# Turning the first half of the next batch's normed heads, its evictions and the two peels behind it one unit later in a hand-ordered attention and MoE kernel

## The chip, the cores and the metric

The kernel runs on one core of one Trainium2 chip. The metric is the device time of one execution in microseconds (us): the median of three runs, and beside it one execution that the hardware profiler recorded. All work is in float32, with the scores in bfloat16 parts.

## The reference

The input is x of 8 batches by 512 tokens by 128 features. Cut to what matters, with `rms` and `ln` for the two norms:

```python
xn = rms(ln(x)) * ln1_w                      # per token
q, k, v = xn @ Wq, xn @ Wk, xn @ Wv          # 16 heads of 8 features
q, k = q / |q|, k / |k|                      # per head ("normed heads")
attn = softmax((q @ k.T + bias[bucket(pos)]) * scale, causal)
y = (attn @ v) @ Wo + ln(x)
a = relu(rms(y) @ W1) @ W2 + y
x = x + ln(a)
# then a mixture of experts: 8 experts, the best 2 of each token
x = x + ln(moe(ln(x)))
```

## The kernel before

The work is written out by hand for the five engines. Each engine has its own program, and semaphores join them. The attention runs as a loop over 8 bodies, one for a batch (`b` from 0 to 7), of 20 units each (`n` from 0 to 19): 4 groups of 4 heads by 5 units of scores. In each unit TensorE (PE) multiplies keys by queries into one of two score banks (`SC`, line 730 to 740), ScalarE (ACT) takes the exponential of that bank (line 1019), VectorE (DVE) and GpSimd (POOL) multiply it by a table of the position bias (lines 447, 454, 455, 1367), and PE later multiplies the result by the values into the bank `OA` (line 748; `pv01`, `pv23` and `pv4` are its three parts for a group).

Beside the units of batch `b` each body does three other things, a piece at a time: the tail of batch `b-1` (out projection, feed-forward, norms, with the turnings `yt` and `zt`, the products `wo`, `h0` to `h3` and `ffn` in the two banks `M1`), the routing of batch `b-2` (`rx`, `logits`, and in odd bodies `count`), and the preparation of batch `b+1` in the bank `M0`. When a piece is issued stands in tables by engine, `PE_AT`, `ACT_AT`, `DVE_AT` and `POOL_AT`: the number is the unit behind whose scores (on PE) or whose exponential (on ACT) the piece stands in that engine's queue. Within a unit PE's order is: scores, `pv23` or `pv4`, turnings and peels into `M0`, then the pieces in `M1`. ACT's order is: the exponential, then the evictions of `M0`, then those of `M1`.

The piece that the change touches is the turning of queries (`m` = 0) and keys (`m` = 1) of batch `b+1`, which splits them into three bfloat16 parts:

- `pre_turn` (line 675), called here turn0 for `m` = 0: PE turns the normed heads into `M0`, after `qk_norm` from DVE (line 1354).
- `first_part` (line 1085) and `second_part` (line 1089), on ACT: each copies `M0` to the array `PP` in bfloat16.
- `peel` (line 714), on PE: it takes the part just copied from `M0`, so that the next part is what is left. peel00 waits for `first_part`, peel01 for `second_part`.
- `third_part` (line 1093), on ACT, copies what is left and gives `M0` free. The DMA that sends the parts of `m` = 0 to memory and the second turning (`m` = 1, unit 8) wait for that.

Beside it stand, in the same units: `yt` (line 643) waits for `YN` from DVE (line 1384), ACT evicts it to `YT` in its unit 4 (line 1106), `wo` (line 813) reads `YT` in unit 6, DVE adds and stores `Y` (line 1390), `zt` (line 643) turns `Y` in unit 7, ACT evicts it to `ZT` in its unit 7, and `h0` (line 822) reads `ZT` in unit 8. In bodies 0 to 6 there is a next batch to turn; body 7 has none. Body 0 has no tail of an earlier batch, but makes the last pieces of the bias table in its units 6 and 7 (lines 690, 703, evicted by line 1135).

Of the kernel before, what the change touches and what calls it, by code (L numbers as in the profile page):

```python
# [39 lines left out]

PE_AT = (dict(val=1, turn0=4, turn1=8, xt=-5, qk0=-4, qk1=-2, rx=3, logits=4, vsum=1, o0=3, o1=3, yt=5, wo=6, zt=7, h0=8, h1=9, h2=10, h3=10, ffn_a=12, ffn=13, count=6, peel00=5, peel01=6, peel10=9, peel11=10),
    dict(rx=0, logits=1, vsum=0, count=3, o0=1, o1=2, yt=3, wo=5, zt=6, h0=7, h1=7, h2=7, h3=7, ffn_a=8, ffn=8))
ACT_AT = (dict(val=2, seed=1, xt=-6, qk0=-5, qk1=-2, out0=12, out1=1, rx=2, rexp=6, yt=4, ysq=12, zt=7, h0=8, h1=9, h2=10, h3=10, xb2=3, part0=4, half0=4, last0=6, part1=8, half1=9, last1=10, xar=-7, xa=1),
    dict(out1=0, rx=0, xb2=2, rexp=3, yt=4, zt=6, ysq=6, h0=6, h1=6, h2=7, h3=7, xa=3))
DVE_AT = (dict(norm0=-3, norm1=1, norm2=1, lg=2, top2=3, top2b=3, vsum=0, o0=1, o1=1, wo=4, ffn=13, astat=13, place=5, place2=6, tab0=6, tab1=6, tab2=9, ln=16, xstat=16, xb=19),
    dict(lg=1, top2=1, top2b=2, vsum=0, place=3, place2=3, tab0=4, tab1=17, tab2=21, o0=1, o1=2, wo=5, ffn=8, astat=9, ln=12, xstat=13, xb=15))
# [23 lines left out]
def block_kernel(nc, x_d, ln1_d, wq_d, wk_d, wv_d, rel_d, scale_d, wo_d, ln2_d, w1_d, w2_d,  # L72
# [30 lines left out]
    with ExitStack() as ctx:  # L103
# [242 lines left out]
        def uses(body):  # L346

            return sorted((k for k in M1_USES if (body % 2 and 3 <= body <= NB + 1 if k == "count" else
                                                  2 <= body <= NB + 1 if k in ROUTE_USES else 1 <= body <= NB)),
                          key=PE_AT[body >= NB].get)  # L350

# [132 lines left out]
        def positions(b):  # L484

            return range(NU if b < NB else STEPS if b == NB else EARLY - STEPS)
# [145 lines left out]
        def _(pe):  # L632
# [23 lines left out]
            def pre_qk(b, i):  # L656
                take0(b, 1 + i)
                if b == 0 and i == 0:
                    pe.wait_ge(wq_rdy, 1)
                for k in range(2):  # L660
                    t = 2 * i + k
                    mm = pe.matmul(M0[:, 2 * D * k:2 * D * (k + 1)], XART[:, P * t:P * (t + 1)], WQKV[:, 0:2 * D], start=True, stop=True)
                mm.then_inc(m0_full, 1)
# [282 lines left out]
            pre_qk(1, 1)  # L946
            PRE = PE_AT[0]
            for b in range(NB + 2):
                at = PE_AT[b >= NB]
                for n in positions(b):  # L950
# [60 lines left out]
        def _(act):  # L1011
# [124 lines left out]

            PRE = ACT_AT[0]
            act.preload_act_table_set("natural_log_exp_and_others")
# [22 lines left out]
            for b in range(NB + 2):  # L1161
                at = ACT_AT[b >= NB]
                for n in positions(b):
# [739 lines left out]
```

## Time and profile before

| what | us |
|---|---|
| median of 3 runs | 599.91 |
| lowest and highest of them | 597.42, 601.9 |
| the profiled execution | 604.16 |
| its span, first to last instruction | 602.4 |

In rows of the timeline the columns are: start, duration, engine, line, operation, what is written and from what, shapes, how many instructions are merged in the row, and in square brackets the idle time of the engine before them with what ended it. Rows of PE that overlap are a pipeline: the distance between two starts is what an instruction takes of the engine. A few records of PE are missing; peel00's are among them.

### The profile page before, as it was taken

What the parts mean: (1) busy time and instruction counts of PE and PEld (TensorE: products, weight loads), DVE (VectorE), ACT (ScalarE), POOL (GpSimd) and SP (SyncE); (2) the same over time, 40 slices, a digit from 0 to 9 for tenths busy, and PEclk for the clock granted to TensorE, in tenths of its full rate; (3) what the DMA queues carried; (4) which work ended last, traced back from release to release, by engine and by line L of the source; (5) the groups of instructions that cost most, each with busy time, mean ns of one, the idle gap of its engine ahead of it and who ended that gap; (6) DMA issues with size and microseconds to landing.
All of it is one profiled execution on the core that took longest, in us unless ns stands there. A gap on an engine that the chain in (4) does not pass through costs nothing.

```text
span 602.4 us, 14609 instructions
## 1 busy us (share of the span) xinstructions
PE 533.3 (89%) x4952; PEld 395.1 (66%) x4969; DVE 384.1 (64%) x1095; ACT 395.5 (66%) x880; POOL 353.6 (59%) x449
## 2 busy tenths in 40 slices
PE   7999899999899799988998899989877599999991
PEld 5655456456456455644664666979877599999960
DVE  6834574966975947997848868527653256555347
ACT  3488988978878789769788686544432245545525
POOL 6104536645547797258787158476678755555645
PEclk9999999999989999999899999999998799999996
DMA  7345423203214222222734512221222203321174
GB/s 191 78 139 146 127 84 107 80 28 106 81 46 117 93 94 92 70 96 87 173 126 132 125 49 56 59 59 42 64 67 62 64 27 81 92 62 37 33 284 139
DMA packets 47016, 55.62 MB, mean 92 GB/s; under 512 B 7376, under 2 KB 41056, under 8 KB 44784
## 3 DMA queue, kind: packets, MB, share of 16 engines
q1 hardware_dynamic: 42624, 45.76, 26.6%
q0 software_dynamic: 4320, 8.92, 4.5%
q8 instruction: 42, 0.69, 0.5%
q14 instruction: 30, 0.25, 0.2%
HBM read 36.27 MB, written 18.92 MB: 92 GB/s over the span
## 4 chain that ended last, share of the span: by engine, by line
PE 50%; DVE 22%; ACT 10%; issue 6%; POOL 4%; another core or an unknown queue 3%; DMA 3%; DVEq 0%; SPq 0%; ACTq 0%; POOLq 0%
PE SC L871 12%; PE OA L748 7%; PE OA L881 6%; PE M L822 4%; PE M L786 3%; ACT arena L1019 2%; PE SC L730 2%; PE SC L734 2%; DVE SS L1334 2%; DVE arena L1354 2%; POOL RZ L1770 1%; DVE arena L454 1%; DVE arena L455 1%; PE M L643 1%
## 5 line engine op out<-in xcount | busy, mean ns | idle before, releaser
L1019 ACT ACTIVATE arena<-SC 128x1024 f32<-128x1024 f32 x160 | 162.1, 1038 | 19.8 <-PE SC L735 18.8
L871 PE MATMUL SC<-arena 128*128 128x128 f32 (+1 forms) x852 | 108.8, 279 | 0.0
L871 PEld LDWEIGHTS SC<-arena 128*128 128x128 f32 (+1 forms) x852 | 101.6, 187 | 0.4 <-issue 0.3
L1786 POOL DMA_INDIRECT slots<-XBA,IDX x64 | 73.0, 1140 | 37.6 <-DVE IDX L1459 20.8
L748 PE MATMUL OA<-arena 128*32 128x256 f32 (+1 forms) x1536 | 86.7, 351 | 6.2 <-DVE arena L455 4.9
L1507 DVE TENSOR_TENSOR arena<-arena,SC 128x256 f32<-128x256 f32 (+1 forms) x142 | 43.6, 348 | 69.1 <-issue 23.4
L881 PE MATMUL OA<-arena 128*128 (+1 forms) x426 | 63.3, 286 | 16.1 <-DVE arena L1507 10.1
L881 PEld LDWEIGHTS OA<-arena 128*128 128x128 f32 (+1 forms) x426 | 55.6, 199 | 18.8 <-issue 18.8
L748 PEld LDWEIGHTS OA<-arena 128*32 128x32 f32 x1536 | 40.3, 110 | 39.6 <-issue 16.6
L454 POOL TENSOR_TENSOR arena<-arena 128x512 f32<-128x512 f32 x32 | 41.8, 1308 | 41.3 <-ACT arena L1019 41.1
L1797 POOL DMA_INDIRECT ytok<-YSA,XGA x39 | 38.7, 993 | 38.8 <-ACT YSA L1122 32.8
L447 POOL TENSOR_TENSOR arena<-arena 128x512 f32<-128x512 f32 x23 | 31.8, 1384 | 42.7 <-ACT arena L1019 42.4
L1116 ACT ACTIVATE arena<-SC 128x256 f32<-128x256 f32 (+1 forms) x142 | 38.8, 327 | 26.4 <-PE SC L871 25.4
L1367 DVE TENSOR_TENSOR arena<-arena 128x1024 f32<-128x1024 f32 x32 | 40.7, 1271 | 18.4 <-ACT arena L1019 18.4
L1515 DVE COPY arena<-arena 128x704 f32 x71 | 38.3, 540 | 16.2 <-issue 13.1
L1797 POOL DMA_INDIRECT ytok<-arena x32 | 32.5, 1014 | 25.4 <-ACT arena L1122 22.3
L447 DVE TENSOR_TENSOR arena<-arena 128x512 f32<-128x512 f32 x41 | 36.9, 903 | 12.7 <-ACT arena L1019 12.7
L454 DVE TENSOR_TENSOR arena<-arena 128x512 f32<-128x512 f32 x32 | 28.3, 885 | 22.6 <-ACT arena L1019 22.5
L730 PE MATMUL SC<-arena 72*128 72x512 bf16 x128 | 38.4, 381 | 3.7 <-ACT arena L1019 2.6
L734 PE MATMUL SC<-arena 72*128 72x384 bf16 x128 | 35.5, 332 | 0.9 <-ACT arena L1019 0.2
L1122 ACT ACTIVATE YSA<-OA,XGA 128x128 f32<-128x128 f32 x39 | 14.4, 369 | 32.8 <-PE OA L881 21.3
L822 PE MATMUL M<-ZT,W 128*128 128x512 f32 x64 | 31.9, 602 | 2.9 <-ACT H1T L1106 2.0
(244 smaller groups left out, 1076.9 us busy)
## 6 DMA issues: line engine op xcount, KB each, us to landing
arena<-parts SPq DMA_DIRECT2D x90, 192.0 KB
parts<-arena SPq DMA_DIRECT2D x16, 384.0 KB
arena<-ytok SPq DMA_DIRECT2D x8, 512.0 KB, 6.4
XGA<-slots SPq DMA_DIRECT2D x39, 65.0 KB
arena<-slots SPq DMA_DIRECT2D x32, 65.0 KB
X<-in_L_attn_x SPq DMA_DIRECT2D x4, 512.0 KB, 5.7
out<-X SPq DMA_DIRECT2D x8, 256.0 KB, 2.5
arena<-parts SPq DMA_DIRECT2D x12, 96.0 KB
```

The costliest lines, as they stand in the source:

```text
L447: return eng.tensor_tensor(v, v, tab, ALU.mult)
L454: return [eng.tensor_tensor(a, a, TAB[:, h0:h0 + 3:2, P:3 * P], ALU.mult), eng.tensor_tensor(z, z, TAB[:, h0:h0 + 3:2, P:2 * P], ALU.mult)]
L730: mm = pe.matmul(s[:, 512 * i:512 * i + 512], KS[0:ROWS, h, 0:P], QS[0:ROWS, h, :], start=True, stop=True)
L734: pe.matmul(s[:, 512 * i:512 * i + 384], KS[0:ROWS, h, P:2 * P], QS[0:ROWS, h, P:4 * P], start=True, stop=True)
L748: mm = pe.matmul(OA[32 * j:32 * j + 32, q0:q0 + n], vals[:, t, 32 * h:32 * h + 32], probs(j), start=first, stop=last, skip_group_check=True)
L822: mm = pe.matmul(M1[:, :], W1[:, P * c:P * (c + 1)], ZT[:, :], start=True, stop=True)
L871: mm = pe.matmul(SC[0:n, r % 2, 512 * m + P * c:512 * m + P * (c + 1)], WSEL[s % 4][:, I * m + i0:I * m + i0 + n], XGT[r % 2], start=True, ...
L881: mm = pe.matmul(OA[:, 0:P], HTB[r % 2][0:n, P * c:P * (c + 1)], WALL[0:n, bass.ds(off + 2 * I + P * c, P)], start=c == 0, stop=c == NIC - 1)
L1019: act.activation(EB[u], SC[:, n % 2, :], ACT.Exp).then_inc(exp_done, 1)
L1507: ins = dve.tensor_tensor(HTB[r % 2][0:k, c0:c1], SGB[r % 2][0:k, c0:c1], SC[0:k, r % 2, 512 + c0:512 + c1], ALU.mult)
L1786: pool.indirect_dma_start(out=slots_d.ap(), out_offset=bass.IndirectOffsetOnAxis(ap=IDX[b // 2 % 2][:, k, T * r + t:T * r + t + 1], axis=0 ...
L1797: pool.indirect_dma_start(out=ytok_d.ap(), out_offset=bass.IndirectOffsetOnAxis(ap=XG[r][:, D + 1:D + 2].bitcast(I32), axis=0), in_=YS[r], ...
```

## The change

Six numbers of the two tables are raised by one: on PE turn0, peel00 and peel01, on ACT the first, second and third copies of `m` = 0.

```diff
-PE_AT = (dict(..., turn0=4, ..., peel00=5, peel01=6, ...),
+PE_AT = (dict(..., turn0=5, ..., peel00=6, peel01=7, ...),
-ACT_AT = (dict(..., part0=4, half0=4, last0=6, ...),
+ACT_AT = (dict(..., part0=5, half0=5, last0=7, ...),
```

PE's queue in units 4 and 5 of body 4, the difference with the semaphores that each row waits for (748 is `pv01`, 675 turn0, 832 `logits`, 730 the scores of unit 5, 714 peel00, 643 `yt`):

```order
 L748 MATMUL OA<-arena 32x256 [waits v2f_rdy,m0_free,o_out,mul_pool,mul_dve]
 L748 MATMUL OA<-arena 32x256 x7
+L832 MATMUL M<-RT,XBT 128x8 [waits m1_free0,m1_free1]
+L832 MATMUL M<-RT,XBT 128x8 x3
+L730 MATMUL SC<-arena 128x512 [waits exp_done]
+L730 MATMUL SC<-arena 128x512
 L675 MATMUL M<-IDN,arena 128x128 [waits qk_norm,m0_free]
 L675 MATMUL M<-IDN,arena 128x128 x3
...
-L714 MATMUL M<-arena,NIB 128x512 [waits part1_rdy]
 L643 MATMUL M<-IDN,YN 128x128 [waits yn_rdy,m1_free0]
 L643 MATMUL M<-IDN,YN 128x128 x3
```

The logits and the scores of unit 5 now stand ahead of turn0, and no peel stands between turn0 and `yt`.

PE's queue in unit 6 of the same body, behind `pv23` (748) and ahead of `wo` (813):

```order
 L748 MATMUL OA<-arena 32x256 x3
 L748 MATMUL OA<-arena 32x128 x8
-L714 MATMUL M<-arena,NIB 128x512 [waits part2_rdy]
+L714 MATMUL M<-arena,NIB 128x512 [waits part1_rdy]
 L813 MATMUL M<-WO,YT 128x128 [waits m1_free0,m1_free1]
 L813 MATMUL M<-WO,YT 128x128 x3
```

peel00 has taken the place of peel01 there; peel01 has gone to unit 7, behind `pv4` and ahead of `zt`.

ACT's queue in units 4 to 7 of body 4, before (1019 are the exponentials of units 4, 5 and 6, and 7; 1085, 1089 and 1093 the three copies):

```order
L1019 ACTIVATE arena<-SC 128x1024 [waits pv_done,qk_done]
L1085 ACTIVATE arena<-M 128x512 [waits parts_out0,m0_full]
L1089 ACTIVATE arena<-M 128x512 [waits rest_full]
L1106 ACTIVATE YT<-M 128x512 [waits m1_full1]
L1019 ACTIVATE arena<-SC 128x1024 [waits pv_done,qk_done] x2
L1093 ACTIVATE arena<-M 128x512 [waits rest_full]
L1019 ACTIVATE arena<-SC 128x1024 [waits pv_done,qk_done]
L1106 ACTIVATE ZT<-M 128x512 [waits m1_full1]
```

and the same units after the change:

```order
L1019 ACTIVATE arena<-SC 128x1024
L1106 ACTIVATE YT<-M 128x512
L1019 ACTIVATE arena<-SC 128x1024
L1085 ACTIVATE arena<-M 128x512
L1089 ACTIVATE arena<-M 128x512
L1019 ACTIVATE arena<-SC 128x1024 x2
L1093 ACTIVATE arena<-M 128x512
L1106 ACTIVATE ZT<-M 128x512
```

The first two copies have moved from ahead of the eviction `YT` to behind the exponential of unit 5, and the third from behind the exponential of unit 6 to behind that of unit 7, directly ahead of the eviction `ZT`.

## Rows read from the trace of the kernel before

**Rows 1.** Page, part 1: busy time of PE, share, instructions.

```profile
PE 533.3 (89%) x4952; PEld 395.1 (66%) x4969; DVE 384.1 (64%) x1095; ACT 395.5 (66%) x880; POOL 353.6 (59%) x449
```

**Rows 2.** Groups by line, ACT: busy, mean ns, idle before with releasers.

```profile
L1089 ACT ACTIVATE arena<-M 128x512 bf16<-128x512 f32 x16 | 9.6, 600 | 9.0 <-remote 8.9
L1085 ACT ACTIVATE arena<-M 128x512 bf16<-128x512 f32 x16 | 9.6, 599 | 6.0 <-PE M L675 6.0
```

**Rows 3.** Timeline of PE, body 4, units 4 to 8.

```profile
208.46 0.66 PE L675 MATMUL M<-IDN,arena 128*128 128x128 f32 x4
...
210.41 0.60 PE L643 MATMUL M<-IDN,YN 128*128 128x128 f32 x4
...
211.37 1.08 PE L748 MATMUL OA<-arena 128*32 128x256 f32 x24
212.38 0.39 PE L714 MATMUL M<-arena,NIB 128*128 128x512 bf16 x1
212.60 1.05 PE L813 MATMUL M<-WO,YT 128*128 128x128 f32 x8
...
214.03 0.64 PE L748 MATMUL OA<-arena 128*32 128x256 f32 x8
214.60 0.66 PE L643 MATMUL M<-IDN,Y 128*128 128x128 f32 x4
...
216.03 1.10 PE L822 MATMUL M<-ZT,W 128*128 128x512 f32 x2
```

**Rows 4.** Timeline of ACT, body 4, units 4 to 7.

```profile
209.15 0.60 ACT L1085 ACTIVATE arena<-M 128x512 bf16<-128x512 f32 x1 [0.42 <-PE M L675]
210.61 0.60 ACT L1089 ACTIVATE arena<-M 128x512 bf16<-128x512 f32 x1 [0.86 <-remote]
211.10 0.59 ACT L1106 ACTIVATE YT<-M 128x512 f32<-128x512 f32 x1
211.58 1.95 ACT L1019 ACTIVATE arena<-SC 128x1024 f32<-128x1024 f32 x2
213.39 0.63 ACT L1093 ACTIVATE arena<-M 128x512 bf16<-128x512 f32 x1
...
215.29 0.60 ACT L1106 ACTIVATE ZT<-M 128x512 f32<-128x512 f32 x1
```

**Rows 5.** Timelines of DVE, PE and ACT, body 1, units 4 to 7.

```profile
82.17 0.74 DVE L1384 COPY YN<-VROW 1x128 f32<-1x128 f32 x1
83.06 0.63 PE L643 MATMUL M<-IDN,YN 128*128 128x128 f32 x4 [1.04 <-DVE YN L1384]
83.72 0.60 ACT L1106 ACTIVATE YT<-M 128x512 f32<-128x512 f32 x1 [0.43 <-PE M L643]
...
87.97 0.60 ACT L1106 ACTIVATE ZT<-M 128x512 f32<-128x512 f32 x1
```

**Rows 6.** Timelines of PE, DVE and ACT, body 2, units 4 to 7.

```profile
121.24 0.63 PE L675 MATMUL M<-IDN,arena 128*128 128x128 f32 x4 [0.82 <-DVE arena L1354]
...
122.71 0.21 DVE L1384 COPY YN<-VROW 1x128 f32<-1x128 f32 x1
...
128.39 0.60 ACT L1106 ACTIVATE ZT<-M 128x512 f32<-128x512 f32 x1
```

**Rows 7.** Timelines of ACT and PE, body 0, units 4 to 6.

```profile
49.78 0.60 ACT L1089 ACTIVATE arena<-M 128x512 bf16<-128x512 f32 x1 [0.48 <-remote]
...
50.35 1.05 PE L703 MATMUL M<-H1T 128*32 128x256 f32 x24
```

**Rows 8.** Timeline of PE, body 3 (unit 6) and body 5 (unit 12).

```profile
167.61 0.41 PE L835 MATMUL M<-MM,TRI 128*128 128x64 f32 x2 [0.44 <-DVE MM L1431]
...
266.70 1.77 PE L748 MATMUL OA<-arena 128*32 128x256 f32 x32 [1.10 <-DVE arena L455]
```

**Rows 9.** Busy time by stretch, body 3, units 7 and 8: engines, PEclk, DMA.

```profile
170.00:172.00 2.00, 2.00 (x14) 1.00 (x13) 1.86 (x10) 1.02 (x1) 0.00 (x0) 0.50 0.00 0
```

**Rows 10.** Timeline of ACT, body 4, unit 12.

```profile
225.17 1.02 ACT L1019 ACTIVATE arena<-SC 128x1024 f32<-128x1024 f32 x1 [1.48 <-PE SC L735]
```

More of the change, by code:

```diff
@@ L37 @@
 RSQRT_SEED = float(0x5F3759DF)
-PE_AT = (dict(val=1, turn0=4, turn1=8, xt=-5, qk0=-4, qk1=-2, rx=3, logits=4, vsum=1, o0=3, o1=3, yt=5, wo=6, zt=7, h0=8, h1=9, h2=10, h3=10, ffn_a=12, ffn=13, count=6, peel00=5, peel01=6, peel10=9, peel11=10),
+PE_AT = (dict(val=1, turn0=5, turn1=8, xt=-5, qk0=-4, qk1=-2, rx=3, logits=4, vsum=1, o0=3, o1=3, yt=5, wo=6, zt=7, h0=8, h1=9, h2=10, h3=10, ffn_a=12, ffn=13, count=6, peel00=6, peel01=7, peel10=9, peel11=10),
     dict(rx=0, logits=1, vsum=0, count=3, o0=1, o1=2, yt=3, wo=5, zt=6, h0=7, h1=7, h2=7, h3=7, ffn_a=8, ffn=8))
-ACT_AT = (dict(val=2, seed=1, xt=-6, qk0=-5, qk1=-2, out0=12, out1=1, rx=2, rexp=6, yt=4, ysq=12, zt=7, h0=8, h1=9, h2=10, h3=10, xb2=3, part0=4, half0=4, last0=6, part1=8, half1=9, last1=10, xar=-7, xa=1),
+ACT_AT = (dict(val=2, seed=1, xt=-6, qk0=-5, qk1=-2, out0=12, out1=1, rx=2, rexp=6, yt=4, ysq=12, zt=7, h0=8, h1=9, h2=10, h3=10, xb2=3, part0=5, half0=5, last0=7, part1=8, half1=9, last1=10, xar=-7, xa=1),
     dict(out1=0, rx=0, xb2=2, rexp=3, yt=4, zt=6, ysq=6, h0=6, h1=6, h2=7, h3=7, xa=3))
```

## The prediction

> **What bounds the kernel now.** I read the page's busy shares first, then the groups by line for the waits in front of the moved pieces, and then the timelines of PE and ACT through units 4 to 8 of each of the seven bodies with a next batch. PE is busy for 89% of the span [rows 1]. The groups show what the change aims at: ACT stands 6.0 us ahead of its 16 first copies, all of it for the turning, and 9.0 us ahead of its 16 second copies, which wait for a peel ("remote") [rows 2]. Of these sums the 7 pieces of the first half that move hold something over half.
>
> The timelines show what lies behind those waits. In body 4 (body 6 repeats it with the same waits of 0.42 and 0.86) PE has no gap from turn0 to h0: yt, scores, pv23, peel01, wo, pv4, zt and h0 follow each other [rows 3]. There ACT waits for PE, and its waits cost nothing. What ends last is a chain: yt, eviction YT, wo, DVE's Y, zt, eviction ZT, h0. The ZT eviction is over at 215.29 + 0.60 = 215.89, and h0 starts at 216.03 [rows 3, 4]. In body 1 PE stands 1.04 ahead of yt, until DVE's YN is there [rows 5]; in body 2 it stands 0.82 ahead of turn0, for DVE's normed heads [rows 6].
>
> **What the change does, part by part.** No instruction is added or removed. Three things move.
>
> (1) Turn0 behind the scores of unit 5. Where the normed heads are late, PE no longer stands: 0.82 in body 2 goes, and about as much in body 3, which looks the same. That is no gain by itself, since yt then waits for YN. In body 2 YN ends at 122.71 + 0.21 = 122.92 whatever PE does, and in body 1 yt starts 0.15 after YN's end (82.91, 83.06) [rows 5, 6]. So yt starts at 123.07 at the earliest.
>
> (2) The first two copies from ahead of YT to behind the exponential of unit 5. ACT then meets yt with nothing to do, and the time that it spends waiting there was the time in which it made the two copies. They now stand between YT and ZT, in the chain that ends last.
>
> (3) peel00 behind pv23. In body 4 yt loses the peel ahead of it (212.60 - 212.38 = 0.22) and starts at 210.19, ends at 210.79, and YT starts 0.03 later, as the first copy does behind turn0 (208.46 + 0.66, then 209.15), at 210.82 [rows 3, 4].
>
> The length from the start of YT to the start of ZT on ACT is the term that carries the sum. By the distances of body 4: YT 0.48, the exponential of unit 5 0.91 (half of 213.39 - 211.58), the first copy 0.60 to its end, 0.03 to peel00, its 0.39, 0.03 to the second copy, that copy 0.49 (211.10 - 210.61), two exponentials of 0.91 each, the third copy 0.49. Together 5.24, against 4.19 (215.29 - 211.10) before [rows 3, 4]. PE keeps up with this: pv23 is done at 212.16, so it stands some 0.6 for the first copy ahead of peel00, a wait that it doesn't have now; wo follows at about 213.0, zt ends near 215.9, before ZT can start.
>
> Body by body, as the start of ZT and so of h0:
> - Bodies 4 and 6: 210.82 + 5.24 = 216.06 against 215.29: +0.77 each.
> - Body 1: YT can't come earlier than 83.72, since yt waits for YN. 83.72 + 5.24 = 88.96 against 87.97 [rows 5]: +0.99.
> - Body 2: yt 123.07, done 123.67, YT 123.70, ZT 128.94 against 128.39 [rows 6]: +0.55.
> - Body 3: PE stands 0.44 ahead of its count for DVE's routing [rows 8], which the change doesn't touch. The later wo lies in that wait; only peel01's 0.22 is new behind it, up to double that at the lower clock that stands there [rows 9]: +0.3.
> - Body 5: by the same terms about +0.6 at ZT, but in unit 12 PE stands 1.10 for DVE's product (line 455) [rows 8]. DVE is late there by its own routing work, so the shift lies inside that wait: 0.
> - Body 0 has no yt. peel00 goes behind the table pieces of unit 6 (1.05) and pv23 (about 1.0), so the second copy moves from 49.78 to about 52.0 [rows 3, 7]. The exponential of unit 5 (0.91) is now done ahead of it, which leaves 1.3 at unit 6, and PE, which no longer stands for the first copy ahead of its scores, gives back some 0.5 by unit 8: between 0 and +1.3. I take +0.8, which this working comes to.
>
> Sum: 0.8 + 0.99 + 0.55 + 0.3 + 0.77 + 0 + 0.77 = 4.2.
>
> The third copy one unit later frees M0 later, so the second turning could wait in unit 8. It comes right ahead of ZT on ACT, 0.49 before it, and h0 waits for ZT anyway: nothing more. The DMA of the first half's parts starts later by about a unit; the rows it feeds are first read in the next body, ten to twenty microseconds on, so that is covered; without that cover the next body's first scores would move by the same 1 to 2 us. No queue of SP or POOL changes its order. POOL's product for unit 6 starts about 1 us later, and its reader pv01 of unit 9 moves by nearly as much.
>
> Behind h0 each engine waits for another, so I carry the shift to the body's end, except in body 5. The bounds: 0.6 more if body 5 hides nothing and 0.2 if body 3 pays the double, +5.0; and if bodies 3, 4 and 6 hide theirs, +2.3.
>
> Against the profiled execution of 604.16 this gives 608.4. That execution stands 0.7% over the median of the runs, 599.91; 4.2 of 600 is the same within 0.03, so the forecast is 599.91 + 4.2 = 604.1.
>
> **The rivals.**
>
> *Hidden behind later waits.* In unit 12 of body 4 ACT stands 1.48 for scores [rows 10], longer than the scores' own records explain, and bodies 3 and 6 have such waits too. If something that doesn't move sets these, 3, 4 and 6 lose their 1.8, and the time is 602.3; if the same holds in the first bodies, 600. Against it: in bodies 1 and 2 the same wait ends with the scores' end.
>
> *Not slower, a gain.* The waits for the normed heads go (0.82 and about 0.8), and the second copy's wait is hidden. This decides at pv23: if the first copy is over before pv23 ends, peel00 doesn't wait and the copies cost ACT nothing that PE needs. In body 4 it misses by 0.6 (212.8 against 212.16) [rows 3, 4]. If the exponential of unit 5 ran that much earlier, only the 1.6 of gain is left: 598.3. The outer bound of this side is all 15 us of ACT's waits [rows 2], of which at most the first half's is in play; I give that no weight, since PE has no gap there in bodies 4 and 6.
>
> *The clock falls.* In body 3 the granted clock is 0.50 from 170 to 172 [rows 9], which is the level of 1.2 GHz, behind a stretch in which PE stood 0.44 and then ran many small products. The change puts a stand of 0.6 ahead of peel00 in nearly every body. PE was busy through all 2.00 us of that stretch and at half the clock did half the work, so a fall like it costs 1.0 us; one more in each of seven bodies makes 7, and 611. The Trainium skill ("TensorE: Matmul & The Clock Gate", "A second HAM failure mode: psum-queue depth-cycling") says that TensorE's clock swings between its two levels where the engine idles often for short times between its groups of matmuls. The trace speaks against it here: PE stood 1.04 in body 1 and 0.82 in body 2 [rows 5, 6], and zt and h0 behind them run at the quick level.
>
> **How the numbers follow.** The forecast 0.58, hidden 0.2, gain 0.1, clock 0.12. About 1% is what a measurement of this kernel can tell from no change, that is 6 us. The forecast's own range is 602.2 to 604.9, and 600 to 607 with the spread of the runs (4.5 between lowest and highest). The range that takes in the gain and part of the clock is 598.3 to 608.5. Slower by over 1% (over 605.9): all of the clock's cases and a seventh of the forecast's, 0.2. Faster by over 1%: under half of the gain's, 0.04. Within 1%: 0.76.
>
> **What would show it.** Right: ACT stands about 2 us ahead of YT in bodies 4 and 6 and has no copy there; the second copy follows the first after about 0.45 of waiting; YT to ZT takes about 5.2; PE stands about 0.6 ahead of peel00 and h0 starts 0.05 to 0.2 behind ZT's end; body 5's wait of 1.10 shrinks to about 0.5; body 7 is as long as before. Wrong: YT to ZT stays near 4.2, h0 keeps its distance from pv01 in each body, or the granted clock falls in bodies where it is 1.00 now.

## The result and the profile after

The changed kernel takes 607.8 us (median of 10 runs, 603.85 to 611.06) against 599.46 for the kernel before (10 runs beside them, 597.42 to 603.3). The ratio is 1.0126, with a 95% interval of 1.009 to 1.0162: slower by about 7.5 us (8.3 between the two medians). The forecast was 4.2 slower, and a time of 604.1. The measured time lies above the forecast's own range of 602.2 to 604.9, also above 607, where the spread of the runs ended it, and only inside the wide range up to 608.5, which takes in a part of the falls of the clock. The profiled execution took 605.92, its span is 604.2.

In the body that the forecast was worked out on, body 4, nearly everything is where it was put. This is PE's timeline of the changed kernel there, units 4 to 8 (it answers to [rows 3]):

```profile
213.75 0.59 PE L730 MATMUL SC<-arena 72*128 72x512 bf16 x2
214.18 0.60 PE L675 MATMUL M<-IDN,arena 128*128 128x128 f32 x4
214.61 0.60 PE L643 MATMUL M<-IDN,YN 128*128 128x128 f32 x4
...
215.58 1.08 PE L748 MATMUL OA<-arena 128*32 128x256 f32 x24
217.53 1.05 PE L813 MATMUL M<-WO,YT 128*128 128x128 f32 x8 [0.88 <-ACT arena L1085]
...
221.29 1.10 PE L822 MATMUL M<-ZT,W 128*128 128x512 f32 x2
```

And ACT's there (it answers to [rows 4]):

```profile
215.25 0.60 ACT L1106 ACTIVATE YT<-M 128x512 f32<-128x512 f32 x1 [2.15 <-PE M L643]
215.74 1.02 ACT L1019 ACTIVATE arena<-SC 128x1024 f32<-128x1024 f32 x1
216.65 0.60 ACT L1085 ACTIVATE arena<-M 128x512 bf16<-128x512 f32 x1
217.73 0.60 ACT L1089 ACTIVATE arena<-M 128x512 bf16<-128x512 f32 x1 [0.48 <-remote]
...
220.51 0.63 ACT L1106 ACTIVATE ZT<-M 128x512 f32<-128x512 f32 x1
```

YT to ZT is 220.51 - 215.25 = 5.26 (5.24 was worked out), ACT stands 2.15 ahead of YT (about 2), the second copy waits 0.48 (about 0.45), and h0 starts 0.15 behind ZT's end. The 0.88 ahead of wo holds peel00 too, whose record is missing: less its 0.22 the stand is 0.66 (some 0.6 was expected). The clock is 1.00 around it.

What had not been seen stands in body 2. PE of the changed kernel there (it answers to [rows 6]):

```profile
121.72 1.07 PE L748 MATMUL OA<-arena 128*32 128x256 f32 x16
124.29 1.06 PE L832 MATMUL M<-RT,XBT 128*128 128x8 f32 x8 [1.50 <-DVE YN L1378]
125.20 0.59 PE L730 MATMUL SC<-arena 72*128 72x512 bf16 x2
125.63 0.60 PE L675 MATMUL M<-IDN,arena 128*128 128x128 f32 x4
126.07 0.91 PE L643 MATMUL M<-IDN,YN 128*128 128x128 f32 x4
126.77 1.06 PE L730 MATMUL SC<-arena 72*128 72x512 bf16 x2
127.76 1.94 PE L748 MATMUL OA<-arena 128*32 128x256 f32 x24
```

DVE beside it:

```profile
120.92 2.52 DVE L1354 TENSOR_TENSOR arena<-arena,RSQ 128x256 f32<-128x256 f32 x4
...
123.74 0.49 DVE L1378 TENSOR_TENSOR YN<-M,RD 128x128 f32<-128x128 f32 x2
...
124.53 0.49 DVE L1378 TENSOR_TENSOR YN<-M,RD 128x128 f32<-128x128 f32 x2
125.05 0.21 DVE L1384 COPY YN<-VROW 1x128 f32<-1x128 f32 x1
```

The logits (line 832) are now first behind pv01, and wait 1.50 for a bank of M1 that DVE drains (line 1378). Before, turn0 stood 0.82 in that place, and the logits' row behind it shows no wait:

```profile
121.94 1.06 PE L832 MATMUL M<-RT,XBT 128*128 128x8 f32 x8
```

Still the logits start at the same point of the body in both kernels, 7.94 behind the start of XA before (121.94 - 114.00; XA is explained at the table below) and 7.96 after (124.29 - 116.33), each time about 0.05 behind the end of DVE's first drain (121.40 + 0.49, and 123.74 + 0.49). PE used to turn the heads while it waited for that drain. Now it turns them behind the logits. Logits, scores and turn0 then follow in PE's queue, so yt starts at 126.07, where YN is ready at 125.05 + 0.21 = 125.26. In body 3 the same wait is 1.47. The groups by line of the changed kernel show both new waits at once:

```profile
L832 PE MATMUL M<-RT,XBT 128*128 128x8 f32 x64 | 8.8, 265 | 3.4 <-DVE YN L1378 3.0 <-ACT XBT L1106 0.5
L813 PE MATMUL M<-WO,YT 128*128 128x128 f32 x64 | 8.5, 276 | 4.0 <-ACT arena L1085 3.5 <-issue 0.5
```

Behind the logits the clock falls: the scores of unit 6 take 1.06 and pv23 1.94, where body 4 has 0.60 and 1.08. By windows of 2 us (the granted clock is the third number from the end):

```profile
124.00:126.00 2.00, 1.71 (x14) 1.52 (x15) 1.93 (x8) 0.00 (x0) 0.02 (x1) 1.00 0.00 0
126.00:128.00 2.00, 2.00 (x13) 1.06 (x14) 1.43 (x3) 0.98 (x2) 0.00 (x0) 0.55 0.03 8
128.00:130.00 2.00, 1.84 (x26) 1.14 (x20) 0.00 (x0) 1.02 (x2) 0.00 (x0) 0.59 0.00 0
130.00:132.00 2.00, 2.00 (x21) 1.30 (x21) 1.05 (x2) 1.94 (x3) 0.35 (x1) 1.00 0.00 0
```

In body 0 the third copy has a price. The second turning waits for it:

```profile
56.49 0.66 PE L675 MATMUL M<-IDN,arena 128*128 128x128 f32 x4 [1.14 <-ACT arena L1093]
```

### The profile page after: what moved, and what is told of

Its sections match the earlier page's. It is cut to its first block, busy times and chain, and to the rows that moved or that the text cites. A ratio compares the mean times of both kernels' runs of the same rounds, so it can differ in the third digit from the quotient of the medians.

```text
span 604.2 us, 14610 instructions
## 1 busy us (share of the span) xinstructions
PE 531.3 (88%) x4953; PEld 393.9 (65%) x4969; DVE 389.8 (65%) x1095; ACT 393.6 (65%) x880; POOL 355.3 (59%) x449
## 4 chain that ended last, share of the span: by engine, by line
PE 50%; DVE 22%; ACT 10%; issue 7%; POOL 4%; another core or an unknown queue 3%; DMA 3%; DVEq 1%; SPq 0%; ACTq 0%; POOLq 0%
PE SC L871 11%; PE OA L748 7%; PE OA L881 6%; PE M L822 4%; PE M L786 3%; ACT arena L1019 3%; PE SC L730 2%; DVE SS L1334 2%; PE SC L734 2%; DVE arena L1354 2%; POOL RZ L1770 1%; PE M L643 1%; DVE arena L455 1%; DVE arena L454 1%
## 5 line engine op out<-in xcount | busy, mean ns | idle before, releaser
L881 PE MATMUL OA<-arena 128*128 (+1 forms) x426 | 61.3, 281 | 14.8 <-issue 7.7
L881 PEld LDWEIGHTS OA<-arena 128*128 128x128 f32 (+1 forms) x426 | 54.1, 194 | 17.3 <-issue 17.3
L454 POOL TENSOR_TENSOR arena<-arena 128x512 f32<-128x512 f32 x32 | 41.8, 1307 | 38.1 <-ACT arena L1019 37.9
L447 POOL TENSOR_TENSOR arena<-arena 128x512 f32<-128x512 f32 x23 | 33.6, 1460 | 51.1 <-ACT arena L1019 50.9
L1367 DVE TENSOR_TENSOR arena<-arena 128x1024 f32<-128x1024 f32 x32 | 42.5, 1328 | 17.0 <-ACT arena L1019 10.4
L454 DVE TENSOR_TENSOR arena<-arena 128x512 f32<-128x512 f32 x32 | 32.5, 1016 | 22.8 <-ACT arena L1019 22.6
L447 DVE TENSOR_TENSOR arena<-arena 128x512 f32<-128x512 f32 x41 | 36.8, 902 | 9.8 <-ACT arena L1019 9.7
L730 PE MATMUL SC<-arena 72*128 72x512 bf16 x128 | 39.7, 392 | 3.5 <-ACT arena L1019 2.2
```

Source lines behind the costliest of these rows:

```text
L447: return eng.tensor_tensor(v, v, tab, ALU.mult)
L454: return [eng.tensor_tensor(a, a, TAB[:, h0:h0 + 3:2, P:3 * P], ALU.mult), eng.tensor_tensor(z, z, TAB[:, h0:h0 + 3:2, P:2 * P], ALU.mult)]
L730: mm = pe.matmul(s[:, 512 * i:512 * i + 512], KS[0:ROWS, h, 0:P], QS[0:ROWS, h, :], start=True, stop=True)
L881: mm = pe.matmul(OA[:, 0:P], HTB[r % 2][0:n, P * c:P * (c + 1)], WALL[0:n, bass.ds(off + 2 * I + P * c, P)], start=c == 0, stop=c == NIC - 1)
```

## The experiments

Each kernel is read body by body. ACT makes XA (lines 1065 and 1066) in unit 1 of each body; in the kernel before it starts at 75.84, 114.00, 154.40, 202.33, 242.70, 288.79 and 329.38 in bodies 1 to 7, and at 385.18 behind body 7. The table gives what each body adds to the distance from these starts, in us. Body 0 is net of what is there ahead of the moved pieces, at the exponential of its unit 4 (47.12 before). "Clock" is the granted clock in the windows 116 to 157 and 157 to 204, about bodies 2 and 3. A fall of the clock is a stretch in which the granted clock is 0.50.

| kernel | 0 | 1 | 2 | 3 | 4 | 5 | 6 | 7 | clock | ratio to before (95%) |
|---|---|---|---|---|---|---|---|---|---|---|
| forecast | 0.8 | 0.99 | 0.55 | 0.3 | 0.77 | 0 | 0.77 | 0 | | 1.007 |
| changed | 0.75 | 0.99 | 2.14 | -0.09 | 0.94 | 0.20 | 0.30 | -0.01 | 0.96, 0.93 | 1.0126 (1.009 to 1.0162) |
| changed, second profile | 0.76 | 1.03 | 1.29 | -1.72 | 0.97 | 0.19 | 0.31 | -0.01 | 1.00, 0.96 | one run |
| before, second profile | -0.01 | -0.03 | 0.00 | -0.03 | -0.02 | -0.03 | 0.00 | -0.03 | 1.00, 0.96 | one run |
| copies only | 0.79 | 1.01 | 0.84 | -2.82 | 0.89 | 0.04 | 0.79 | -0.02 | 1.00, 1.00 | 1.0034 (1.0004 to 1.0064) |
| turn0 only | 0.39 | -0.02 | 4.11 | 0.35 | 1.39 | 0.00 | 0.35 | 3.04 | 0.92, 0.93 | 1.0087 (1.004 to 1.0134) |
| logits behind | 0.75 | 1.04 | 0.65 | -2.85 | 0.92 | 0.05 | 0.85 | 1.50 | 1.00, 1.00 | 1.0046 (1.0001 to 1.0091) |
| fill of 12 | 0.75 | 1.01 | 2.27 | -0.37 | 1.47 | -0.04 | 0.32 | -0.02 | 1.00, 1.00 | 1.0109 (1.0075 to 1.0142) |
| fill of 6 | 0.75 | 1.04 | 1.28 | -2.57 | 0.98 | -0.01 | 0.70 | 2.98 | 1.00, 1.00 | 1.0068 (1.0033 to 1.0103) |
| half later | -0.08 | 0.96 | 1.62 | -2.84 | 0.75 | -0.02 | 0.19 | -0.02 | 0.96, 1.00 | 1.0008 (0.9977 to 1.004) |
| extra copy | 0.00 | -0.01 | 1.64 | -3.09 | 1.88 | 0.93 | 0.08 | -0.48 | 0.96, 1.00 | one run |
| first copy stays | -0.08 | 0.22 | 0.06 | 0.88 | 1.07 | 0.01 | -0.53 | 2.98 | 1.00, 0.93 | 1.0038 (0.9993 to 1.0083) |
| peel behind wo | -0.09 | 0.42 | 0.23 | -2.85 | 0.72 | -0.04 | -0.31 | -0.02 | 1.00, 1.00 | 1.0043 (0.9996 to 1.0089) |
| logits between | 0.00 | -0.02 | -0.38 | 1.05 | 0.00 | 0.06 | 0.07 | 1.50 | 1.00, 0.93 | 0.9977 (0.9947 to 1.0008) |

The change moves nothing in body 7, which has no next batch. Five of the kernels lose 1.50 to 3.04 there all the same, each with a fall of the clock about 10 us into that body. The kernel before and the changed one have none there in either of their profiles.

**The two profiles again.** Kernels without an edit.

> The kernel before, a second profile of it. It tells what of the differences by body is the kernel's and what one execution differs from the next by. If the fall of the granted clock in body 3 belongs to the kernel before, it is there again and bodies 1 to 6 stand within 0.3 of the first profile; if it comes and goes by the execution, body 3 is about 2.8 shorter here. Body 0 may differ by up to 1.0, as it did where nothing in it was changed.

> The changed kernel, a second profile of it, on the same chip as the second one of the kernel before. If the logits' waits of 1.5 and the falls of the clock behind them belong to the changed kernel, both are there again in bodies 2 and 3, with 0.88 ahead of wo in bodies 1, 4, 5 and 6, and bodies 0 to 6 take 5 to 7 us more than those of the kernel before; if they come by the execution, one of them is missing.

The kernel before repeats itself within 0.03 in each body, with its falls of the clock in body 3 and at the end of body 5. In the changed kernel the waits are there again (1.53 and 1.49 ahead of the logits, 0.88 ahead of wo), but the clock stays up in body 2 and falls in body 3 alone, for a shorter time. Granted clock of body 3, first the kernel before, then the changed one, in their second profiles:

```profile
170.00:172.00 2.00, 2.00 (x16) 0.85 (x16) 1.90 (x8) 1.02 (x1) 0.00 (x0) 0.63 0.06 21
172.00:174.00 2.00, 2.00 (x11) 1.60 (x11) 1.81 (x6) 0.84 (x2) 0.20 (x1) 0.51 0.00 0
```

```profile
168.00:170.00 2.00, 2.00 (x17) 0.70 (x19) 1.73 (x8) 1.69 (x3) 0.00 (x0) 0.54 0.06 12
170.00:172.00 2.00, 1.67 (x25) 1.49 (x19) 1.90 (x7) 0.74 (x2) 0.00 (x0) 0.61 0.00 0
```

So the waits belong to the changed kernel, and its falls come and go by the execution. The one in body 2 is worth 2.14 - 1.29 = 0.85 between these two. The total over bodies 0 to 6 is 5.2 in the first profile and 2.8 in the second, not the 5 to 7 expected of it.

**Copies only**: the changed kernel with turn0 back behind pv01.

```diff
-turn0=5
+turn0=4
```

> The changed kernel with turn0 back in PE's unit 4; the copies and peels stay one unit later. Theory (the length from the YT eviction to the ZT eviction carries the loss; in bodies 2 and 3 the logits' wait and the lower clock behind it come on top): bodies 1, 4 and 6 lose as in the changed kernel, +1.0, +0.9, +0.3; bodies 2 and 3 have no 1.5 us wait ahead of the logits, the granted clock there is 1.00 up to pv23, and body 2 loses 0.8 instead of 2.1. YT to ZT takes 5.2 in bodies 1, 2, 4 and 6. Bodies 0 to 6 together +4 to +5. Rival (moving turn0 is the loss): under +2 in all, YT to ZT near 4.2.

**Turn0 only**: the kernel before with turn0 one unit later.

```diff
-turn0=4
+turn0=5
```

> The kernel before with only turn0 one unit later on PE. Theory: YT to ZT on ACT stays at 4.2 to 4.4; PE now stands 0.6 to 0.8 ahead of peel00 for the first copy, in front of yt, so bodies 4 and 6 lose 0.8 each, body 1 nothing (yt waits for YN there anyway), body 2 1.3 or more with the 1.5 us wait ahead of the logits and a lower clock behind it. Bodies 0 to 6 together +3 to +4.5. Rival (the copies are the loss, turn0 is free): within 0.5 of the kernel before in each body.

The copies by themselves cost 0.79 to 1.01 in bodies 0, 1, 2, 4 and 6. Turn0 by itself makes PE stand for the logits' bank and then once more for the first copy, ahead of the peel and yt. The rows in body 2, and the last in body 4:

```profile
122.53 1.06 PE L832 MATMUL M<-RT,XBT 128*128 128x8 f32 x8 [1.53 <-DVE YN L1378]
...
125.73 1.06 PE L643 MATMUL M<-IDN,YN 128*128 128x128 f32 x4 [1.09 <-ACT arena L1085]
...
216.36 0.60 PE L643 MATMUL M<-IDN,YN 128*128 128x128 f32 x4 [0.91 <-ACT arena L1085]
```

Each half alone has a stand of PE for the first copy; both together have one, so their losses don't simply add in bodies 4 and 6. In the medians turn0 alone (1.0087, about 5 us) costs more than the copies alone (1.0034, about 2), with intervals that overlap; the profile of turn0 alone has falls in bodies 2, 3 and 7.

**Logits behind**: the changed kernel with the logits behind the scores of unit 5 and turn0.

```diff
-logits=4
+logits=5
```

> The changed kernel with the logits one unit later too, so that they stand behind the scores of unit 5 and turn0. Theory: in bodies 2 and 3 the scores and turn0 fill 0.9 of the 1.5 us that PE stood ahead of the logits; body 2 loses 1.3 instead of 2.1 and the granted clock there falls less or not at all; YT to ZT stays 5.2 in bodies 1, 4 and 6, which lose what they lose in the changed kernel. Bodies 0 to 6 together +4.5 to +5, against +5.8. Rival (the logits' wait is harmless, since YN ends later anyway): body 2 loses as in the changed kernel, 2.1.

With the logits out of the way the first turning waits 0.32 in place of the logits' 1.50, and the clock stays at 1.00 through bodies 2 and 3. Body 2 costs 0.65, where 0.55 was forecast, and body 3 gains 2.85. This is PE in body 2:

```profile
123.38 0.63 PE L675 MATMUL M<-IDN,arena 128*128 128x128 f32 x4 [0.32 <-DVE arena L1354]
124.08 1.06 PE L832 MATMUL M<-RT,XBT 128*128 128x8 f32 x8
125.20 0.63 PE L643 MATMUL M<-IDN,YN 128*128 128x128 f32 x4
```

**Fill of 12, fill of 6**: the changed kernel with 12, then 6, products more ahead of the logits of bodies 2 and 3. Each product of `keep_busy` shows as two in the trace, so the first run, meant to have six, had twelve.

```diff
+if b < NB - 1 and b in (2, 3) and n == 4:
+    take0(b + 1, 4)
+    keep_busy(6, M0)   # 3 for the fill of 6
```

> The changed kernel with six idle products (128x256, about 0.22 us each, 1.3 together) in the free bank M0 ahead of the logits of bodies 2 and 3, in the time in which PE stood 1.5 us there. Theory that the lower clock behind that wait costs: the granted clock stays at 1.00 through yt, the scores of unit 6 and pv23 in bodies 2 and 3, pv23 takes 1.0 instead of 1.9, body 2 loses 1.2 instead of 2.1, body 3 nothing. Rival (the clock falls for another reason or costs nothing): pv23 in body 2 stays at 1.9, or it goes to 1.0 and body 2 still loses 2.1.

> The changed kernel with half of the earlier fill: six products of 0.24 each into the free bank ahead of the logits of bodies 2 and 3, about 1.45 us in a wait of 1.50 and 1.47. They add work whose result is never read. Theory (the granted clock falls behind the logits' wait, and that is a part of the loss of these two bodies): the clock stays 1.00 through bodies 2 and 3, the logits start within 0.2 of where the changed kernel has them (about 124.2 in body 2), pv23 takes 1.07; body 2 loses about 1.2 to 1.4 instead of 2.14, and body 3 gains 2 or more against the kernel before, which has a fall of its own there; 3 to 4 us below the changed kernel, ratio about 1.005. Rival (the clock in these bodies is worth little, the wait itself is the loss): the clock stays up but bodies 2 and 3 stay at +2.1 and -0.1, as the fill of double length had it.

Twelve products took 2.86 and made the logits late themselves, so that run says only that the clock stays at 1.00 behind them; it falls later, at the end of body 3 (0.66 and 0.50 from 204 to 208). Six fit: the logits start where the second profile of the changed kernel has them (their start less XA's: 123.89 - 115.92 = 7.97, and 124.20 - 116.25 = 7.95).

```profile
122.27 1.56 PE L649 MATMUL M<-IDN 128*128 128x256 f32 x6
123.89 1.06 PE L832 MATMUL M<-RT,XBT 128*128 128x8 f32 x8
```

Body 2 then costs 1.28, as it does in the second profile without a fall, and body 3 gains 2.57, as the theory had it. The ratio of 1.0068 lies under 1.0126, but the intervals overlap, and the profiled execution had a fall in body 7 that cost 2.98. Behind the logits of bodies 2 and 3 the two fills show no fall in four cases, and the changed kernel shows three in four. That makes the wait a likely cause of these falls; as falls come and go by the execution, it is not shown beyond doubt.

**Half later**: copies only, with the second copy behind the exponential of unit 6.

```diff
-half0=5
+half0=6
```

> This is the copies-only kernel (turn0 left behind pv01) with the second copy one unit later still, behind the exponential of unit 6. Theory (what is paid is the length on ACT from YT to ZT, with the wait between the two copies in it): the first copy's peel then runs while ACT takes the exponential of unit 6, so the 0.45 of waiting between the copies goes and YT to ZT falls from 5.26 to 4.7 to 4.85 in bodies 1, 2, 4 and 6; these bodies lose about 0.4 to 0.5 each against the kernel before, where copies alone lost 0.8 to 1.0; in sum about 2 us less than copies-only, before what the clock does. Rival (the loss is the place of the copies behind YT as such, or PE's later peels): YT to ZT may shrink, but the bodies still lose 0.8 to 1.0 each.

The theory on the length of ACT fell here. The wait between the two copies is gone, but YT to ZT stays 5.21, and a wait for the scores of unit 7 has come in its place. ACT, then PE, in body 4:

```profile
213.81 0.63 ACT L1089 ACTIVATE arena<-M 128x512 bf16<-128x512 f32 x1
214.85 1.02 ACT L1019 ACTIVATE arena<-SC 128x1024 f32<-128x1024 f32 x1 [0.41 <-PE SC L735]
```

```profile
213.32 1.05 PE L813 MATMUL M<-WO,YT 128*128 128x128 f32 x8 [0.88 <-ACT arena L1085]
```

Those scores stand behind wo, and wo behind the peel that waits for the first copy. Body 0 costs nothing now: its second turning waits 0.25 for the third copy, not 1.14.

**Extra copy**: the kernel before with one more copy on ACT between YT and ZT.

```diff
+if 1 <= b < NB - 1 and n == 5:
+    act.activation(SCR[:, :], XART[:, :], ACT.Copy)
```

> The kernel before with one copy of 128x512 more on ACT behind the exponential of unit 5 in bodies 1 to 6, into a buffer that nobody reads (additional work). Nothing moves on PE. Theory (the length on ACT from YT to ZT sets h0): YT to ZT grows from 4.19 to about 4.8 in bodies 1, 2, 4 and 6, and each of these bodies loses 0.4 to 0.6. Rival (the loss of the change comes from PE's order, from the peels behind pv23, and ACT has 0.6 to spare): YT to ZT grows by less than 0.3, or it grows and the bodies move by less than 0.2.

The rival holds. In body 4 YT starts at 210.69, the added copy at 212.07 and ZT at 214.88, 4.19 apart as before; 4.19 also stands in body 6, 4.25 in body 1, and 4.93 in body 2, where the clock falls. ACT had that much to spare, and bodies 1 and 6 don't move. Body 4 lost 1.88 all the same, with its clock at 0.82 and 0.50 from 232 to 236, far behind ZT, so that body tells nothing.

**First copy stays, peel behind wo**: the copies late, but PE no longer kept waiting for the first one.

```diff
# first copy stays, against copies only
-part0=5, half0=5
+part0=4, half0=6
# peel behind wo, against half later (bodies 1 to 6)
-peel00 ahead of wo
+peel00 behind wo
```

> PE's order is that of the copies-only kernel: turn0 behind pv01, the first peel behind pv23, the second behind pv4. On ACT the first copy is put back ahead of YT, the second stands behind the exponential of unit 6, the third behind that of unit 7. Theory (what is paid in bodies 1, 2, 4 and 6 is PE's stand ahead of the first peel, 0.88 in the row of wo, for a first copy that is made too late): the stand is gone, YT to ZT is 4.2, and these bodies move by less than 0.2 against the kernel before, while two of the three copies and both peels are as late as in the changed kernel; in body 0 the wait for the normed heads' copy stands as in the kernel before. Rival (the peels' place behind pv23 and pv4, or the third copy directly ahead of ZT, costs by itself): the bodies still lose 0.3 to 0.9.

> ACT has the order of the half-later kernel: all three copies behind YT, behind the exponentials of units 5, 6 and 7. PE has the first peel behind wo in place of ahead of it, so that nothing of the tail waits for the first copy. Theory (PE's stand): wo starts right behind pv23, the row of 0.88 is gone, YT to ZT falls from 5.2 to the sum of ACT's own records, 4.7, and bodies 4 and 6 lose 0 to 0.3, body 1 up to 0.5 in place of 0.8 to 1.0. Rival (the copies' place behind YT on ACT is what costs): YT to ZT stays over 5.0 and the bodies lose 0.7 to 1.0.

Both take the stand away. The groups of wo are, in order, half later, first copy stays, peel behind wo:

```profile
L813 PE MATMUL M<-WO,YT 128*128 128x128 f32 x64 | 8.5, 276 | 4.6 <-ACT arena L1085 4.4 <-issue 0.2
```

```profile
L813 PE MATMUL M<-WO,YT 128*128 128x128 f32 x64 | 9.5, 296 | 1.0 <-issue 1.0
```

```profile
L813 PE MATMUL M<-WO,YT 128*128 128x128 f32 x64 | 9.2, 286 | 0.0
```

YT to ZT is 4.49 and 4.63, and bodies 1, 2, 4 and 6 add up to 0.82 and 1.06, against 3.53 for copies only and 3.52 for half later (with its fall in body 2). About 0.5 of that distance is the clock's: copies only has a fall at the end of body 5, as the kernel before has, and these two don't (*Body 6* below). But body 4 keeps 1.07 and 0.72, more than the theory of either run allows. With the first copy ahead of YT the clock is down between 200 and 206, around the start of that body, and its logits are already 0.52 late (7.14 behind XA, against 6.62). With the peel behind wo ZT is only 0.17 late in it (213.51 - 200.38, against 215.29 - 202.33). The rest comes about unit 12, where ACT stands longer than its 1.48 before [rows 10] and PE's next turning waits for it (1021 and 1067 in that kernel are 1019 and 1065 in the others):

```profile
223.94 1.02 ACT L1021 ACTIVATE arena<-SC 128x1024 f32<-128x1024 f32 x1 [1.96 <-PE SC L735]
229.19 0.63 PE L643 MATMUL M<-IDN,arena 128*128 128x128 f32 x4 [0.27 <-ACT arena L1067]
```

With the first copy ahead of YT that stand is 1.98, in extra copy 2.71, in copies only 1.30. What sets it is not shown. In the medians the gain can't be told from copies only either: 1.0038 and 1.0043 against 1.0034, each with some 0.4% on both sides.

**Logits between**: the kernel before, with scores, turn0, logits, peel and yt in this order from body 2 on.

```diff
-turn0=4, logits=4
+turn0=5, logits=5   # turn0=4 in bodies 0 and 1
-peel00 ahead of the M1 pieces
+peel00 behind the logits, ahead of yt (bodies 2 to 6)
```

> The kernel before, with ACT's order as it was. In bodies 2 to 6 the scores of unit 5 go ahead of turn0, and the logits behind turn0 with the first peel behind them; bodies 0 and 1 stay as before. The half of the change that moves turn0, without either of the two losses found. Theory: the wait for the normed heads in bodies 2 and 3 is filled by 0.44 of scores, the logits find their bank drained, YT to ZT stays 4.19 in bodies 4 and 6, and these bodies move by less than 0.2; bodies 2 and 3 gain 0 to 0.5 each, and 2.8 more if the fall of the clock in body 3 goes: 0.995 to 1.000 as a ratio. Rival (turn0 behind the scores makes the first copy, and so YT, later by the scores' 0.44 in each body): bodies 4 and 6 lose 0.4 each, and the ratio is 1.000 to 1.003.

Turn0 behind the scores costs nothing in this order: 0.00 and 0.07 in bodies 4 and 6, -0.38 in body 2, where turn0 waits 0.29 in place of 0.82. Body 3 loses 1.05 with a clock of 0.76 and 0.50 from 170 to 174, and a second fall about 193. At 0.9977 (0.9947 to 1.0008) it is not shown to beat the kernel before.

## Why the prediction was right in its direction and too small in size

*The step that failed* is part (1), turn0 behind the scores of unit 5. It let yt start in body 2 as soon as YN is there, 123.07. The order of PE that stands in the section on the change shows the logits in turn0's old place, with a wait for the M1 banks in their row, and I read them as free. Before, that wait lay behind turn0, which waited 0.82 and then worked. In their new place the logits wait 1.50 and 1.47 in bodies 2 and 3, turn0's 0.44 comes behind them, and yt comes 126.07 - 125.26 = 0.81 after YN's end, where 0.15 was assumed. So yt is 0.23 later in body 2 than before (9.74 behind XA, against 9.51) where the forecast had it 0.44 earlier. With YT to ZT longer by 1.07, that is the 1.29 that body 2 cost without a fall of the clock; with one it cost 2.14. The forecast was 0.55. Logits behind (0.65) and the fill of 6 (1.28, clock up) tell the two parts apart: some 0.6 for the order and 0.85 for the fall, from one profile of each.

*The rival on the clock* was right that the clock matters, and wrong in where. It expected falls behind the stand ahead of peel00. That stand of 0.66 is in bodies 1, 4, 5 and 6 of the changed kernel, and the windows of bodies 1, 4, 5 and 6 give 1.00. The falls in the changed kernel come behind the 1.5 of the logits. Nor is the price always the 1.0 of that rival: one fall is worth 0.85 in body 2, and in body 7 the cost is 1.50 or about 3.0. The Trainium skill ("TensorE: Matmul & The Clock Gate", "A second HAM failure mode: psum-queue depth-cycling") says that the clock swings where the engine often idles for a short time between groups of matmuls. The trace agrees for the fill (waits of 1.50 and 1.47 gone, clock 1.00 in bodies 2 and 3 of one profile) and not for the stand of 0.66. A wait that long is not the only occasion: half later and extra copy have a fall in body 2 without the logits' wait.

*Body 3* was put at +0.3, on the view that the routing hides the shift. The kernel before has a fall of its own there [rows 9], in both profiles, and six of the seven kernels in which the clock stays at 1.00 are 2.57 to 3.09 shorter in this body; the fill of 12 is not, with its logits late and a fall at the end of the body, behind the stretch of the table. The changed kernel has a fall behind the logits instead, and no such gain in the first profile.

*The term that carries the sum*, 5.24 from YT to ZT, measured 5.26, and the losses of bodies 1 and 4 came out at 0.99 and 0.94 for 0.99 and 0.77. But a part of the account was wrong, and the number came out right by luck. It laid all of the loss on ACT's length with the copies in it. Half later takes the wait out of ACT's length and YT to ZT stays 5.21; extra copy shows that ACT had room for one more copy. With the stand gone and all three copies still behind YT, YT to ZT is 4.63 (peel behind wo), so 0.44 of the 1.07 is ACT's own and some 0.6 comes with the stand: the first copy's lateness makes PE stand, and PE, which has no other gap there, loses that time. First copy stays and peel behind wo support it by body 1 (0.22 and 0.42), 2 and 6, and not by body 4.

*Body 0* came out at 0.75 for 0.8, partly by another route: I had put the third copy's new place at nothing, and the second turning waits 1.14 for it. *Body 5* cost 0.20 for 0, but its wait for DVE stays 1.05 and didn't shrink to 0.5: what hides the shift lies elsewhere. Body 7 is as long as before.

*Body 6* cost 0.30 for 0.77, in both profiles, because its start in the kernel before is late by a fall of the clock that the forecast left out. These are the products at the end of body 5, in the kernel before and in the changed one, and the granted clock around the first:

```profile
287.12 2.08 PE L668 MATMUL M<-WQKV,arena 128*128 128x128 f32 x8
292.16 1.16 PE L668 MATMUL M<-WQKV,arena 128*128 128x128 f32 x8
286.00:288.00 2.00, 2.00 (x28) 1.52 (x17) 1.97 (x2) 0.00 (x0) 2.00 (x3) 0.52 0.54 169
```

The logits of the kernel before then come 7.18 behind XA in body 6, where they come 6.62 behind it in body 4; in the changed kernel, without that fall, it is 6.12 in both. Net of this 0.56 body 6 cost 0.86, near the 0.77. In the same way half later has 0.75 there, as in its body 4, turn0 only 0.91, as long as its stand, and first copy stays 0.03.

*The rivals on a gain and on hiding* fell: the first copy does miss pv23's end, by 0.66 for the 0.6 worked out, and the shifts of bodies 1, 2 and 4 reach the next body. Of the bodies that hiding named, body 4 hid nothing, and the small loss of body 6 is the fall in the kernel before.

*What stays open.* The profiles account for 2.8 to 5.2 up to body 7, and the median moved by about 7.5. From body 7's XA to the end of the span the changed kernel is even shorter, 269.0 and 269.5 against 273.0 and 273.0, in body 7 and the part that applies the experts, which the change doesn't touch; the other kernels lie between 267.9 and 274.2 there. Nor are the profiled executions the middle ones: those of the kernel before (604.16 and 604.54) lie above its medians, those of the changed kernel (605.92 and 603.89) below its own. That 4.2 of one execution would be 4.2 of the median was a step too, and it doesn't hold. The mean granted clock of the changed kernel's runs has a median of 0.971, from 0.980 in the run of 603.85 to 0.959 in that of 611.06; the runs of the kernel before in the later groups have 0.975 and 0.978. At (611.06 - 603.85) / 2.1 = 3.4 us for each 0.01 this is an estimate of 1.4 to 2.4 us of further falls in executions that were not recorded. It was not shown where they are. Body 7 is one place in which the other kernels' profiles have them, for 1.50 to 3.04.

## What to carry to other kernels

When a waiting piece is moved later in an engine's queue, look at what now stands first there: its own wait was hidden in the old one, and its row in the order names the semaphore. A copy that waits on one engine for free may be what lets another never wait, so cost the stand of the engine without gaps, and use a neighbour with slack only as a check on it. Where the clock falls in one execution and not in the next, take a second profile of both kernels before a body's difference is put down to the edit.

## What the hardware showed that was not expected

The kernel before repeated each of its bodies within 0.03 us in a second profile, two falls of the clock among them, while the changed kernel, with the same waits in both of its profiles, had a fall in body 2 in only one. Six products whose result nobody reads, 1.56 together in a wait of 1.50, went with a clock of 1.00 through bodies 2 and 3 in the one profile taken; these bodies went from 2.14 and -0.09 to 1.28 and -2.57.

DVE's normed heads (line 1354, four instructions) took 2.52 in body 2 with GpSimd's product running in the middle of them, and 1.43 in body 4 without one. Three of the four took 0.42 each in both; the fourth took 1.50 in body 2. These rows are of the changed kernel, body 2 and then body 4:

```profile
121.63 1.52 POOL L454 TENSOR_TENSOR arena<-arena 128x512 f32<-128x512 f32 x1 [3.63 <-ACT arena L1019]
```

```profile
210.24 1.43 DVE L1354 TENSOR_TENSOR arena<-arena,RSQ 128x256 f32<-128x256 f32 x4
```

The Trainium skill ("SBUF — State Buffer", "SBUF: two separate sides") has these two engines hold one pair of ports in turn, each for a whole instruction, where VectorE's instruction has two inputs in SBUF. The trace agrees that one delays the other, by 1.09 beside a product of 1.52. That is 1.09 of the 1.85 by which YN is later in body 2 than in body 4 (ready 8.93 and 7.08 behind XA).
